# Attention's value matmuls in four column tiles of 32 instead of two of 64

**Trace summary.** The page is one execution under the profiler, slowest core; times in us unless marked ns, Lnnn a source line. Parts: engine busy times, 40 slices in busy tenths (PEclk is TensorE's granted clock), DMA queues, the critical chain, the costliest instruction groups (busy, mean ns, idle before and its releaser), DMA issues. The chain is left out here.

```text
span 3457.1 us, 63388 instructions; the slowest of 8 cores (3409.3 to 3457.1 us)
## 1 busy us (share of the span) xinstructions
PE 3125.3 (90%) x23108; PEld 1250.3 (36%) x23108; DVE 2373.8 (69%) x2648; ACT 1673.3 (48%) x1873; POOL 274.0 (8%) x491
## 2 busy tenths in 40 slices
PE   0589896799489999999999999999989799999998
PEld 0244443233123333333333333333334344444444
DVE  4665652579378888888988888889857554444444
ACT  1444230678376666666666666666635422222221
POOL 1112111122110000000000000001000000000000
PEclk7799878899799999999999999999999899999999
DMA  7555513967862411313213113112154300000000
GB/s 233 174 174 174 168 67 104 258 190 227 129 204 56 114 42 48 108 46 95 61 50 106 42 53 103 53 62 79 43 169 141 108 27 25 25 25 25 25 25 25
DMA packets 182076, 335.64 MB, mean 97 GB/s; under 512 B 78048, under 2 KB 108192, under 8 KB 179728
## 3 DMA queue, kind: packets, MB, share of 16 engines
q0 software_dynamic: 55632, 195.54, 18.5%
q1 hardware_dynamic: 123840, 127.65, 13.4%
q10 hardware_dynamic: 2304, 8.39, 0.6%
HBM read 251.82 MB, written 79.71 MB: 96 GB/s over the span
## 5 line engine op out<-in xcount | busy, mean ns | idle before, releaser
L1029 DVE SCALAR_TENSOR_TENSOR plo<-p 128x1024 bf16<-128x1024 f32 x1024 | 1201.0, 1220 | 331.6 <-ACT p L916 328.0
L916 ACT ACTIVATE p<-s_ps,negCp 128x1024 f32<-128x1024 f32 x1024 | 1090.0, 1112 | 524.6 <-PE s_ps L828 524.2
L828 PE MATMUL s_ps<-qg,kg 64*128 64x512 bf16 x6144 | 767.5, 382 | 122.7 <-ACT p L916 73.4
L848 PE MATMUL o_ps<-p,vg 128*64 128x512 bf16 x4096 | 647.5, 395 | 0.0
L828 PEld LDWEIGHTS s_ps<-qg,kg 64*128 64x128 bf16 x6144 | 258.8, 94 | 619.1 <-issue 389.9
L848 PE MATMUL o_ps<-plo,vg 128*64 128x512 bf16 x2048 | 391.2, 379 | 12.8 <-DVE plo L1029 11.8
L1431 PE MATMUL g_ps<-wg,kq2T 128*128 128x512 fp8e4 x1024 | 389.3, 380 | 1.6 <-PEq L1173 1.6
L1433 PE MATMUL u_ps<-wu,kq2T 128*128 128x512 fp8e4 x1024 | 389.1, 380 | 0.0
L345 PE MATMUL ring<-wvp,hp 128*128 128x512 bf16 x1536 | 364.3, 402 | 2.9 <-DVE v L565 2.9
L860 PE MATMUL sum_ps<-p,onesb 128*32 128x512 bf16 x2048 | 330.0, 400 | 0.0
L860 PE MATMUL sum_ps<-plo,onesb 128*32 128x512 bf16 x2048 | 313.9, 385 | 0.0
(11 more groups left out here) (173 smaller groups left out, 2492.5 us busy)
## 6 DMA issues: line engine op xcount, KB each, us to landing
xn<-xs SPq DMA_DIRECT2D x32, 512.0 KB, 8.0
xb<-xT SPq DMA_DIRECT2D x8, 2048.0 KB, 19.2
d_h<-hp POOLq DMA_DIRECT2D x16, 1024.0 KB, 5.5
d_v<-vo POOLq DMA_DIRECT2D x64, 256.0 KB, 2.4
kg<-d_h SPq DMA_DIRECT2D x16, 1024.0 KB, 10.5
abuf<-wgT POOLq DMA_DIRECT2D x32, 512.0 KB, 6.7
dbuf<-wmodT POOLq DMA_DIRECT2D x32, 512.0 KB, 6.0
vg<-d_v SPq DMA_DIRECT2D x16, 1024.0 KB, 22.0
```

The lines of the kernel that those rows point to most:

```text
L828: mm = pe.matmul(s_ps[it % 2][:, hh * 512:(hh + 1) * 512], kg[lp][t2][base:base + 64, kc * 128:(kc + 1) * 128], qg[rp][t2][base:base + 64, ...
L848: pe.matmul(o_ps[b % 2][64 * hh:64 * hh + 64, :], vg[lp][t2][:, vcol:vcol + 64], rt[:, hh * 512:(hh + 1) * 512], start=(pi == 0 and kc == ...
L916: p_ready.up(act.activation(p32[it % NP][:], s_ps[it % 2][:], AF.Exp, bias=negCp[:, pair:pair + 1], scale=0.125))
L1029: plo_ready.up(dve.scalar_tensor_tensor(plo[it % NP][:], p32[it % NP][:], CENTRE, phi[it % NP], op0=AL.mult, op1=AL.subtract))
```

**Timings so far.**

- median of 3 runs: 3459.62 us (3445.88 to 3842.6)
- the profiled execution's own time: 3458.7 us
- its span on the slowest core (core 5): 3457.1 us, cores 3409.3 to 3457.1
- TensorE busy over the span: 3125.3 us (90%), 23108 matmuls
- VectorE, ScalarE busy over the span: 2373.8 us (69%), 1673.3 us (48%)
- 1500 to 1900 us: TensorE, VectorE, ScalarE busy: 398.24, 347.22, 247.60 of 400 us, granted clock 1.00
- 700 to 1100 us: the same: 328.18, 287.43, 275.01 of 400 us, granted clock 0.91
- 1100 to 2400 us: TensorE's waits for others: 9.2 us, 15 times, for `plo` of VectorE
- 690 to 1100 us: TensorE's waits for the exponentials: 66.9 us, 9 times, longest 39.9 us
- value matmuls (L848), 128x512 with 64 columns of weights: 6144, mean 395 ns (high) and 379 ns (low)
- row sum matmuls (L860), 128x512 with 32 columns: 4096, mean 400 ns (high) and 385 ns (low)

**Reference program.**

```python
xw  = einsum('bhtd,hde->bhte', x_h, w_att_val)
att = softmax(einsum('bhte,bhse->bhts', xw, x_h) / sqrt(d))
vx  = x @ wv_w.T + wv_b
o   = einsum('bhts,bhsd->bhtd', att, vx)
...
x = x + ga * (o @ out_w.T + out_b)
h = layernorm(x) * (1 + cb) + sb
x = x + gb * ffn(h)          # bit-linear: quantized activations, ternary weights
```

**Modification.** In `values`, each head's 64 output columns are made by two matmuls of 32 columns instead of one of 64. The four matmuls of a step write the same four quarters of the same PSUM bank, from the same weights and the same moving tiles; tiles 0 and 1 read the first head's 512 columns and tiles 2 and 3 the second's. The three products, their order and the row sums are as before.

```diff
                             rt = phi[jt % NP] if rp == 0 else plo[jt % NP][:]
-                            for hh in range(2):
-                                vcol = kc * 128 + 64 * hh
-                                pe.matmul(o_ps[b % 2][64 * hh:64 * hh + 64, :],
-                                          vg[lp][t2][:, vcol:vcol + 64],
+
+                            for j in range(4):
+                                hh = j // 2
+                                vcol = kc * 128 + 32 * j
+                                pe.matmul(o_ps[b % 2][32 * j:32 * j + 32, :],
+                                          vg[lp][t2][:, vcol:vcol + 32],
                                           rt[:, hh * 512:(hh + 1) * 512],
                                           start=(pi == 0 and kc == 0),
                                           stop=(pi == 2 and kc == KC - 1),
-                                          tile_position=(0, 64 * hh))
+                                          tile_position=(0, 32 * j))
```

**Predicted.** TensorE was taken to bound attention; 0.09 to 0.11 us saved in each of 512 double iterations makes 46 to 56 us, about 47 after stretches that gain less, giving 3412 us, range 3375 to 3462.

**Effect.** Faster: a run takes 1.2% less time than it did.

The changed kernel takes 0.9884 of the time of the kernel before, 95% interval 0.9854 to 0.9914, over 22 runs of each; that is 40 us of 3460, between 30 and 50. (The plain medians, 3465.28 us after and 3464.09 before, hold runs in which one die or both ran at a lower clock; the ratio leaves them out.) The prediction was 3412 us, a ratio of 0.986.

A forecast was written before the change was run, and what follows sets the result against it.

The forecast's parts named there:

- The bound: Attention: TensorE sets the pace, busy 398 of 400 us between 1500 and 1900 us; two iterations take 3.42 us.
- The steps stay: Value matmuls: matmuls and weight loads double, but four column tiles run side by side, so six steps stay six.
- The cause: Seam from last values to first row sums, 0.31 us: the extra 0.09 us comes from changing tile shape and goes.
- The sum: Attention: 0.09 to 0.11 us saved in each of 512 double iterations, 46 to 56 us, reduced to about 47 us.
- the row sums' second step: Row sums: their second step takes 0.24 us; the 0.02 us above 0.22 perhaps goes too.
- The 10%: Attention: some 10% of it waits for other engines or a slower clock and gains less.
- room on VectorE: Attention: VectorE, busy 347 of 400 us, has room for the faster pace, as does ScalarE.
- The rival: Value and row sum steps: four loads don't stay hidden, each of six steps takes 0.25 us; 41 us more, 3500 us.
- The issue rate: TensorE instructions: a burst passes at 12 ns each, where 48 in 1.32 us need 27, so the rate should hold.

**Why the prediction was right.**

The changed kernel takes 0.988 of the time, about 3420 us. The prediction was 3412, in a range of 3375 to 3462. Its mechanism is the one that the runs show; of its sum, three parts were off.

In what follows a step is a set of matmuls that run side by side in different tiles of the array, and a seam is the distance between the starts of the last step of one group (scores, values or row sums) and the first step of the next. Inside a group, steps start 0.22 to 0.23 us apart.

**The bound.** It said that TensorE sets the pace of attention, 3.42 us for two iterations. It does: 0.106 us taken out of each two iterations (median 3.43 before, 3.32 after) made the kernel 40 us faster, and 0.23 us put in (row sums moved between the values of one iteration and the next, with the tiles as they were before) made it 4.0% slower.

**The steps stay.** It said that four tiles of 32 columns run side by side as two of 64 do. Doubling the value matmuls left their busy time at 1060 us (before 647.5 + 391.2 = 1039), and six steps still take 1.13 us from the first to the last start.

**The cause.** It put 0.09 us of the 0.31 us between values and row sums down to the change of tile shape. This is the main cause of the measured 1.2%, and the runs show it. With equal shapes the seam is 0.22 us. With the values left at 64 columns and the row sums brought to 64 (without the low parts, to keep the number of steps), the seam was 0.21 us and the ratio 0.987, the same gain. With two more changes between values and row sums in each two iterations, the kernel took 1.040 of the time with unequal shapes, and 0.986 with equal ones. So at this seam neither the change of PSUM tile nor that of the tensors costs anything; it is whether the column widths agree. Narrow tiles as such give little: the first value step behind the scores takes 0.24 us with tiles of 32 and 0.25 with tiles of 64. In the trace the loss goes with the weight loads: within one shape the next group's weights are loaded 0.21 us ahead, while the step before runs; across a change they start only with their own matmuls.

The Trainium skill says in "TensorEngine Tiling (Array Packing)", Key Properties, that changing the tiling mode, and not just the tile, drains TensorE. The trace agrees in so far as the seams across a change take 0.31 to 0.34 us, against 0.21 to 0.23 within one shape. That TensorE is empty in between no row shows: the next matmul starts 0.31 us after one that is listed with 0.38 us.

**The sum.** It came to about 47 us: 0.09 to 0.11 us in each of 512 pairs of iterations, with 10% taken off for stretches in which something else sets the pace. 40 us was measured (30 to 50). The gain in an undisturbed pair was right, 0.106 us: 0.094 at the seam and the rest in the first value step, while the row sums' second step, from which it hoped for 0.02 us, gave 0.006. What was off all lay on one side:

- The 10% was too little. While ScalarE sums the magnitudes of the feed-forward weights, in 191 of 1024 iterations (19%), nothing was gained (412.2 us before, 415.0 after, mean of eight cores). There TensorE waits 62 to 81 us for exponentials, by core, with either kernel, and ScalarE itself waits 83 to 103 us for the weights that DMA brings. This points to the transfers; it was not isolated, and TensorE's own time counts there too, as the order with two more changes of shape took 24 us longer in this part.
- It saw room on VectorE, where in fact TensorE's waits for the low parts grew, from 10 us to between 15 and 17 on every core.
- TensorE stood still for 1 to 10 us, by core, in waits with the label "issue", which it put at nothing (below).

Together: 0.106 x 416 pairs of iterations is 44 us, and less 7 for the low parts 37; from the end of the magnitude sums to the last scores the mean of the eight cores gained 33.3 us, and the one core that had no "issue" wait there gained 36.8.

**The rival.** It feared that four loads a step would not stay hidden and stretch each step to 0.25 us. They stay hidden: the steps are 0.22 to 0.23 us apart.

**The issue rate.** It took 12 ns an instruction, seen in one burst of 64, as proof of room. With 88 loads and matmuls in 3.33 us (38 ns each) there was room enough: the "issue" waits in attention are 1 to 10 us. But the burst was no measure of what can be kept up: with the scores cut into tiles of 32 too, 160 instructions in 3.34 us (21 ns each), TensorE stood still 81 us on the slowest core. The step was sound for this change and would have misled for one twice as large.

**What to carry to other kernels.**

Read the distance of starts across each change of tile shape on TensorE: here each change of the column width cost 0.09 us at the seam, and up to 0.12 us with the step behind it, repeated 512 times. Give neighbouring matmuls one shape, even a narrower one than they need, where the number of steps stays the same; or put the work of one shape together. Count the instructions that this adds, as a short burst can run faster than a long run did here, and look for a stretch in which another engine or a transfer sets the pace before multiplying a gain by all iterations.

**What had not been expected of the hardware.**

- The value step behind a change of shape is longer too: 0.25 us, where the same step with no change ahead of it takes 0.23. Together with the seam this makes about 0.12 us a change (0.23 us for two).
- The seams between the scores (tiles of 64 rows) and their neighbours (128 rows) stay at 0.31 to 0.35 us even when both have 32 columns. That the rows count as the columns do fits, and was not isolated.
- At 21 ns an instruction, kept up through attention, TensorE stood idle for up to 8.9 us at a time on the slowest core, though each undisturbed pair of iterations kept its 3.34 us. That the instruction supply was short is the reading that fits: the instruction queue moved 6.34 MB against 3.98 MB in the changed kernel, and 43 of the 81 us lie between 600 and 1030 us, where the DMA engines are busy 0.77 of the time (0.26 behind it). It was argued, not isolated.
